# Masking of the second cross-attention on GpSimd, its sum from a column of ones, and the experts' results added and stored in the order of their loads

## The edit

The values get a column of ones, so the product's column 256 is the sum of the masked exponentials. GpSimd compares the scores with the threshold and multiplies. VectorE takes the reciprocal of tile i from PSUM behind the maximum of round 5 of tile i + 1, and adds tile i to x behind the maximum of round 1 of tile i + 2. The turned output goes to the queries' PSUM bank. The experts' additions go in the same order as the gathers (two tiles, first choice, then second choice), in both expert stages, and the last one stores x two tiles at a time from SyncE, in place of the stage that stored all of it.

```diff
 def sorted_experts(...):
...
+        ADDS = [(t, k) for t0 in range(0, TILES, 2) for k in range(SLOTS) for t in (t0, t0 + 1)]
...
-                for t in range(TILES):
-                    for k in range(SLOTS):
-                        i = SLOTS * t + k
-                        pool.indirect_dma_start(yg[:, i, :], None, ys_d,
-                                                bass.IndirectOffsetOnAxis(ap=where[:, k, t:t + 1], axis=0)).then_inc(gathered[i], 16)
+                for t, k in ADDS:
+                    i = SLOTS * t + k
+                    pool.indirect_dma_start(yg[:, i, :], None, ys_d,
+                                            bass.IndirectOffsetOnAxis(ap=where[:, k, t:t + 1], axis=0)).then_inc(gathered[i], 16)
...
+                if out is not None:
+                    flat = out.rearrange("b (s p) d -> p (b s) d", p=P)
+                    for t in range(0, TILES, 2):
+                        sp.wait_ge(x_added, SLOTS * (t + 2))
+                        sp.dma_start(flat[:, t:t + 2, :], x_sb[:, t:t + 2, :]).then_inc(x_stored, 16)
+                    sp.wait_ge(x_stored, 16 * (TILES // 2))
...
-                for k in range(SLOTS):
-                    for t in range(TILES):
-                        i = SLOTS * t + k
-                        dve.wait_ge(gathered[i], 16)
-                        if k:
-                            dve.wait_ge(x_added, t + 1)
-                        dve.scalar_tensor_tensor(out=x_sb[:, t, :], in0=yg[:, i, :], scalar=weight[:, k, t:t + 1],
-                                                 in1=x_sb[:, t, :], op0=ALU.mult, op1=ALU.add).then_inc(x_added, 1)
+                for n, (t, k) in enumerate(ADDS):
+                    i = SLOTS * t + k
+                    dve.wait_ge(gathered[i], 16)
+                    if k:
+                        dve.wait_ge(x_added, ADDS.index((t, 0)) + 1)
+                    dve.scalar_tensor_tensor(out=x_sb[:, t, :], in0=yg[:, i, :], scalar=weight[:, k, t:t + 1],
+                                             in1=x_sb[:, t, :], op0=ALU.mult, op1=ALU.add).then_inc(x_added, 1)
...
 def xattn1(nc, name, c, x_sb, ins):
...
-        vals = sb("vals", [P, 2, KTILES, D])
+        vals = sb("vals", [P, 2, KTILES, D + 1])
...
+            @block.gpsimd
+            def _(pool):
+                last = KEEP - 1 - 8 * (ROUNDS - 1)
+                pool.memset(vals[:, :, :, D:D + 1], 1.0).then_inc(ones_set, 1)
+                for i in range(TILES):
+                    t = i % CH
+                    pool.wait_ge(dstep, (i + 1) * (2 * ROUNDS - 1))
+                    if i:
+                        pool.wait_ge(masked, i)
+                    pool.tensor_scalar(keep[:, :], s_sb[:, t, :], top[:, t, ROUNDS - 1, last:last + 1], None,
+                                       ALU.is_ge).then_inc(kept, 1)
+                    pool.wait_ge(kept, i + 1)
+                    pool.wait_ge(expd, i + 1)
+                    pool.tensor_tensor(att[:, t, :], att[:, t, :], keep[:, :], ALU.mult).then_inc(masked, 1)
...
-                        mm = pe.matmul(OB[:, 0:D], attT[0:r, j, :], vals[0:r, s, j, :],
+                        mm = pe.matmul(OB[:, 0:D + 1], attT[0:r, j, :], vals[0:r, s, j, :],
                                        start=(j == 0), stop=(j == KTILES - 1))
...
-                            mm = pe.transpose(OB[:, D + k * P:D + (k + 1) * P], o_sb[:, k * P:(k + 1) * P], c["ident"][:, :])
+                            mm = pe.transpose(QB[:, k * P:(k + 1) * P], o_sb[:, k * P:(k + 1) * P], c["ident"][:, :])
...
-                        act.copy(oT[:, :], OB[:, D:2 * D]).then_inc(oT_copied, 1)
+                        act.copy(oT[:, :], QB[:, 0:D]).then_inc(oT_copied, 1)
...
+                        if r == 1 and i >= 2:
+                            add(i - 2)
+                        if r == 5 and i:
+                            invert(i - 1)
                         if r + 1 < ROUNDS:
                             step(r, dve.match_replace(work[:, :], top[:, t, r, :], left, -3.0e38))
+
+                def invert(i):
+                    dve.wait_ge(av_done, i + 1)
+                    dve.reciprocal(rtotal[:, i % 2:i % 2 + 1], OB[:, D:D + 1]).then_inc(rtotal_done, 1)
+
+                def add(i):
+                    dve.wait_ge(proj_done, i + 1)
+                    dve.tensor_tensor(x_sb[:, i, :], OB[:, 0:D], x_sb[:, i, :], ALU.add).then_inc(x_added, 1)
...
-                        dve.wait_ge(expd, i + 1)
-                        dve.scalar_tensor_tensor(out=att[:, t, :], in0=s_sb[:, t, :],
-                                                 scalar=top[:, t, ROUNDS - 1, last:last + 1], in1=att[:, t, :],
-                                                 op0=ALU.is_ge, op1=ALU.mult,
-                                                 accum_out=total[:, t:t + 1]).then_inc(masked, 1)
-                        dve.wait_ge(masked, i + 1)
-                        dve.reciprocal(rtotal[:, t:t + 1], total[:, t:t + 1]).then_inc(rtotal_done, 1)
                         if t + 1 < CH:
                             find_largest(b, t + 1)
                         elif more:
                             find_largest(b + 1, 0)
-                        dve.wait_ge(proj_done, i + 1)
-                        dve.tensor_tensor(x_sb[:, i, :], OB[:, 0:D], x_sb[:, i, :], ALU.add).then_inc(x_added, 1)
+                        else:
+                            add(i - 1)
+                            invert(i)
+                            add(i)
...
```

More of the change, by code:

```diff
@@ L523, in _, with sorted_experts @@
                 after(dve.tensor_reduce(weight[:, :, :], wpart[:, :, :, :], AX.X, ALU.add))
-def sorted_experts(nc, name, c, x_sb, where, weight, owner, token, wgu, wdn, w_loaded, func, rows_d, ys_d):
+def sorted_experts(nc, name, c, x_sb, where, weight, owner, token, wgu, wdn, w_loaded, func, rows_d, ys_d, out):
     with ExitStack() as ctx:
@@ L547, in sorted_experts @@
         gathered = [sem(f"gathered{k}") for k in range(SLOTS * TILES)]
-        x_added = sem("x_added")
+        x_added, x_stored = sem("x_added"), sem("x_stored")
+        ADDS = [(t, k) for t0 in range(0, TILES, 2) for k in range(SLOTS) for t in (t0, t0 + 1)]
         with nc.Block() as block:
@@ L673, in _, with ffn @@
                 copy_y(STILES - 1)
-                for k in range(SLOTS):
-                    for t in range(TILES):
-                        i = SLOTS * t + k
-                        dve.wait_ge(gathered[i], 16)
-                        if k:
-                            dve.wait_ge(x_added, t + 1)
-                        dve.scalar_tensor_tensor(out=x_sb[:, t, :], in0=yg[:, i, :], scalar=weight[:, k, t:t + 1],
-                                                 in1=x_sb[:, t, :], op0=ALU.mult, op1=ALU.add).then_inc(x_added, 1)
+                for n, (t, k) in enumerate(ADDS):
[5 more added lines that the diff above has]
+                                             in1=x_sb[:, t, :], op0=ALU.mult, op1=ALU.add).then_inc(x_added, 1)
                 dve.wait_ge(x_added, SLOTS * TILES)
-def ffn(nc, name, c, x_sb, ins, layer, lists):
+def ffn(nc, name, c, x_sb, ins, layer, lists, out=None):
     with ExitStack() as ctx:
@@ L709, in ffn @@
         sorted_experts(nc, name + "_ex", c, x_sb, where, weight, owner, token, wgu, wdn, w_loaded,
-                       ACT.Gelu_apprx_tanh if layer else ACT.Silu, rows_d, ys_d)
+                       ACT.Gelu_apprx_tanh if layer else ACT.Silu, rows_d, ys_d, out)
 HV, HK, DH = 32, 16, 128
@@ L2790, in load @@
             full = KEYS // P
-            sp.dma_start(vals[:, s, 0:full, :], ins["ctx"][b, 0:full * P, :].rearrange("(j p) d -> p j d", p=P)
+            sp.dma_start(vals[:, s, 0:full, 0:D], ins["ctx"][b, 0:full * P, :].rearrange("(j p) d -> p j d", p=P)
                          ).then_inc(ctx_loaded[s], 16)
-            sp.dma_start(vals[0:KEYS - full * P, s, full, :], ins["ctx"][b, full * P:KEYS, :]
+            sp.dma_start(vals[0:KEYS - full * P, s, full, 0:D], ins["ctx"][b, full * P:KEYS, :]
                          ).then_inc(ctx_loaded[s], 16)
@@ L2807, in xattn1 @@
         s_sb = sb("s_sb", [P, 2, KEYS])
-        work = sb("work", [P, KEYS])
+        work, keep = sb("work", [P, KEYS]), sb("keep", [P, KEYS])
         att = sb("att", [P, 2, KEYS])
@@ L2811, in xattn1 @@
         top = sb("top", [P, 2, ROUNDS, 8])
-        negmax, total, rtotal = sb("negmax", [P, 2]), sb("total", [P, 2]), sb("rtotal", [P, 2])
+        negmax, rtotal = sb("negmax", [P, 2]), sb("rtotal", [P, 2])
         o_sb, oT = sb("o_sb", [P, D]), sb("oT", [P, D])
@@ L2816, in xattn1 @@
         QB, OB = ps("QB", [P, 512]), ps("OB", [P, 512])
-        coef_step, coef_act = sem("coef_step"), sem("coef_act")
+        coef_step, coef_act, ones_set, kept = sem("coef_step"), sem("coef_act"), sem("ones_set"), sem("kept")
         q_done, q_ready, scored, s_copied = sem("q_done"), sem("q_ready"), sem("scored"), sem("s_copied")
@@ L2884, in _ @@
                 pe.wait_ge(loaded, 96)
```

(16 more changed lines are left out.)

## What the kernel has to compute

```python
def _L1_xattn_ref(x, ...):                       # x normalised; K_mem = V_mem = ctx (8, 1601, 256)
    Q = (x @ W_qkv.T)[..., :D]
    coef = (alpha * beta_q + (1.0 - alpha) * beta_k) * scale * tau
    scores = coef * jnp.einsum('bsd,bnd->bsn', Q, K_mem)
    scores = scores - jnp.max(scores, axis=-1, keepdims=True)
    thr = jax.lax.top_k(scores, 54)[0][..., -1:]
    scores = jnp.where(scores < thr, -jnp.inf, scores)
    att = jax.nn.softmax(scores, axis=-1)
    return jnp.einsum('bsn,bnd->bsd', att, V_mem) @ W_o.T

def _L1_ffn_ref(x, ...):                         # 8 experts, 2 for each token
    # router: softmax, the two largest, renormalised, times the expert's scale
    h = gelu(xs @ gate[e]) * (xs @ up[e]);  y = h @ down[e]
    return sum over the 2 choices of weight * y
```

## Where the time went without the edit

| what | before |
|---|---|
| time, median of 3 | 4460.29 us |
| the profiled execution: its time; its span | 4465.82 us; 4464.1 us |
| busy: PE, DVE, ACT, POOL | 83%, 67%, 43%, 29% |
| masks of the second cross-attention (L3015), first and last start | 3787.2 and 4191.8 us, 16 of them, so 26.97 us apart on average |
| in 3787 to 4222 us: busy of 435.00 us, DVE; PE | 411.93 us; 277.74 us, granted clock 0.83 |
| idle time of TensorE before the 16 turned attentions (L2871) | 144.7 us, so 9.0 us each, released by the mask of L3015 |
| POOL tensor_tensor of 128x512 f32 (L1157), mean | 1162 ns |
| queries (L2852), their copy (L2927) and the first scores after | start 4016.46, 4018.39 and 4019.17 us |
| 32 waits of the experts' additions (L680) for their gathers, both stages | 71.1 us idle |
| store of x (L78): size, issue to landing | 2048 KB, 7.5 us |

### Profiler output for the unedited kernel

The page is one execution under the profiler, slowest core; times in us unless marked ns, Lnnn a source line. Parts: engine busy times, 40 slices in busy tenths (PEclk is TensorE's granted clock), DMA queues, the critical chain, the costliest instruction groups (busy, mean ns, idle before and its releaser), DMA issues. The chain is left out here.

```text
span 4464.1 us, 78710 instructions
## 1 busy us (share of the span) xinstructions
PE 3717.4 (83%) x30590; PEld 2361.6 (53%) x30590; DVE 2981.2 (67%) x5212; ACT 1912.4 (43%) x3750; POOL 1316.7 (29%) x1289
## 2 busy tenths in 40 slices
PE   6999999929999999999969999997757996666574
PEld 4544444417778778777734444444533453444452
DVE  4799999965555555555457766766327885999632
ACT  3655555514444444444425555555213453222221
POOL 2344444445555555555410000000233000000023
PEclk8999999969999999999979999997778897888777
DMA  3555555544444444444253443431225332111123
GB/s 104 187 185 180 180 180 180 163 151 133 127 131 127 126 128 126 124 128 127 71 148 99 105 109 90 111 91 57 72 79 178 92 88 65 59 59 59 57 77 92
DMA packets 504191, 518.44 MB, mean 116 GB/s; under 512 B 291272, under 2 KB 419792, under 8 KB 484112
## 3 DMA queue, kind: packets, MB, share of 16 engines
q1 hardware_dynamic: 497008, 494.79, 35.9%
q0 software_dynamic: 6816, 18.62, 1.5%
HBM read 334.89 MB, written 178.01 MB: 115 GB/s over the span
## 5 line engine op out<-in xcount | busy, mean ns | idle before, releaser
L2283 ACT ACTIVATE xat_ex<-xat_SC 128x1024 f32<-128x1024 f32 (+1 forms) x416 | 426.1, 1024 | 392.3 <-PE xat_SC L2194 376.9
L1058 DVE SCALAR_TENSOR_TENSOR gdn_f_cv<-gdn_f_PJ,gdn_f_cw,gdn_f_cv 128x510 f32<-128x510 f32 (+2 forms) x768 | 523.9, 737 | 62.0 <-ACT gdn_f_cv L1010 61.9
L946 PE MATMUL gdn_f_PJ<-gdn_f_wq,gdn_xnT 128*64 128x256 f32 x4096 | 486.6, 385 | 48.7 <-DVE gdn_f_cv L1058 35.3
L946 PEld LDWEIGHTS gdn_f_PJ<-gdn_f_wq,gdn_xnT 128*64 128x64 f32 x4096 | 278.3, 137 | 302.4 <-DVE gdn_f_cv L1058 102.5
L2343 DVE TENSOR_SCALAR xat_ex<-xat_ex,xat_high 128x1024 f32<-128x1024 f32 (+1 forms) x416 | 308.2, 750 | 156.0 <-ACT xat_ex L2283 153.9
L1010 ACT ACTIVATE gdn_f_cv<-gdn_f_PJ,gdn_f_cw 128x512 f32<-128x512 f32 x256 | 175.7, 686 | 324.0 <-PE gdn_f_PJ L946 324.0
L2215 PE MATMUL xat_PV<-xat_ex,xat_vv 128*17 128x256 f32 (+1 forms) x3328 | 278.5, 409 | 26.7 <-DVE xat_ex L2343 26.6
L2194 PE MATMUL xat_SC<-xat_qst,xat_kst 96*128 96x256 bf16 (+1 forms) x1664 | 269.5, 287 | 31.1 <-DMA xat_kst<-xat_k_parts 30.9
L2194 PEld LDWEIGHTS xat_SC<-xat_qst,xat_kst 96*128 96x128 bf16 (+1 forms) x1664 | 149.8, 102 | 200.1 <-issue 129.6
L957 PE MATMUL gdn_f_ZB<-gdn_f_wz,gdn_xnT 128*128 128x512 f32 x512 | 253.9, 618 | 0.0
L1485 PE MATMUL gdn_m_bank<-gdn_m_wo,gdn_m_ogT 128*128 128x256 f32 x1024 | 252.1, 390 | 0.7 <-ACT gdn_m_ogT L1592 0.7
(11 more groups left out here) (373 smaller groups left out, 8318.5 us busy)
## 6 DMA issues: line engine op xcount, KB each, us to landing
gdn_kqv_d<-gdn_f_kqv SPq DMA_DIRECT2D x64, 1024.0 KB, 7.2
gdn_m_kqv<-gdn_kqv_d SPq DMA_DIRECT2D x64, 1024.0 KB, 5.2
xat_kst<-xat_k_parts SPq DMA_DIRECT2D x144, 256.0 KB, 5.0
gdn_sz_d<-gdn_f_sz SPq DMA_DIRECT2D x64, 512.0 KB, 3.6
gdn_m_gcb<-gdn_gc_rows SPq DMA_DIRECT2D x128, 256.0 KB, 4.2
gdn_m_sz<-gdn_sz_d SPq DMA_DIRECT2D x64, 512.0 KB, 3.5
xat_k_parts<-xat_parts SPq DMA_DIRECT2D x24, 768.0 KB, 3.6
gdn_f_wq<-in_gdn_wq SPq DMA_DIRECT2D x8, 1536.0 KB, 7.4
```

Source lines behind the costliest of these rows:

```text
L946: mm = pe.matmul(PJ[q % NPJ][64 * m:64 * m + 64, k, :], xnT[:, kt, t0:t0 + 64], wq[:, g % 2, kt, which, m * T:(m + 1) * T], start=(kt == 0 ...
L1058: ins_ = dve.scalar_tensor_tensor(out=cv[:, q % NPJ, :, s:T], in0=PJ[q % NPJ][:, :, 0:T - s], scalar=cw[:, g, e, j:j + 1], in1=cv[:, q % N ...
L2283: act.activation(ex[0:r, g % NE_, :, :], SC[g % 2][0:r, :, :], ACT.Exp, scale=0.25).then_inc(exped, 1)
```

## Timing with the edit

The edit cost 1.9% of the run time.

The changed kernel took 4546.59 us (median of 6 runs, 4539.72 to 4553.89) beside 4460.64 us of the kernel before (median of 6): ratio 1.0193, 95% interval 1.0181 to 1.0204, so 86 us slower. The profiled execution took 4550.58 us, with a span of 4548.9 us.

A forecast was written before the change was run, and what follows sets the result against it. The chain from the late reciprocal to the next scores was to bound the second cross-attention, with VectorE waiting: +63 us there, +18 for TensorE's lower clock, -16 in the expert stages, giving 4525 us, range 4498 to 4556.

The forecast's parts named there:

- the place of one 0.17 us instruction: Second cross-attention: reciprocal behind round 5's maximum, 21.3 us after the next tile's first one, holds back the following tile's scores.
- What VectorE saved: Second cross-attention: masked multiply (1.88 us) and its reciprocal leave VectorE, whose work per tile falls to about 25.2 us.
- The period without the clock: Second cross-attention: 30.0 us per tile, 2.7 more with queries, 31.4 on average; fourteen periods give 62 us.
- The lower clock: Second cross-attention: after about 7 us idle, TensorE starts the chain at half speed, 1 to 2 us per tile, +18.
- The edges: Ends of the second cross-attention: the first two tiles save 4 us, the last mask costs 5.
- The expert stages: Additions following their loads: about -5 us in each of two stages; storing by two tiles and one barrier: -6; together -16.
- GpSimd's masks: Second cross-attention: POOL's mask, priced at about 3.6 us for 1601 columns, is off the path except at the last tile.

## Looking back

### Why the prediction was right, and which of its sizes were off

The prediction said 4525 us with a range of 4498 to 4556, and slower with a chance of 0.93; measured were 4546.59 us. The direction, the mechanism and the range held; four terms of the sum were off.

The main cause, as predicted, is the place of one 0.17 us instruction. The reciprocal of a tile's sum was put behind the maximum of round 5 of the next tile, 21.2 us after that tile's first maximum, while its input was ready about 7 us earlier. TensorE computes the scores of the tile after only behind the scaling by this reciprocal, the turned output and the projection, so VectorE ran out of tiles: 118.4 us of idle time before 14 first maxima, and a period of 33.44 us in place of 26.97, 14 times, +90.6 us. With the reciprocal one round earlier and nothing else changed the kernel took 4484.06 us, 62.5 us less (58 by the ratios to the kernel before, 1.0193 and 1.0064). With only the reciprocal moved to that late place in the kernel before, its mask still on VectorE, it took 4591.44 us beside 4458.13.

What VectorE saved was real and worth little: without the mask (1.88 us) the first interval fell from 26.66 to 24.65 us, but behind it VectorE waited for scores. That is where the expected gain went: into idle time of the engine that was relieved.

**The period without the clock**, from one tile's first maximum to the next one's, was predicted at 31.4 us on average and the rows give the same: 21.19 us to the reciprocal, 0.26 to the scaling, 8.44 at full clock to the last copied score (11.24 with queries), 0.10 to the next maximum, so 30.0 us, and 32.8 in every second period.

**The lower clock** was a term that was too small: 1.3 us per period predicted, 33.44 - 31.4 = 2.0 measured, so 28 us and not 18. TensorE idled for 6.4 to 7.8 us ahead of all these chains but the first. In two of them the granted clock was 0.79 and 0.83, a mixture of the levels of 1.2 and 2.4 GHz; one was read in parts, and had 0.50 up to the projection's end. A matmul of the projection took 655 ns on average where it had taken 405. With the reciprocal two rounds earlier TensorE idled for 0.9 us there, the clock was 1.00 and the projection took 405 ns. The price did not follow the length of the wait: with the reciprocal one round earlier TensorE idled for only 2.4 to 4.1 us, and the chain still lost 1.6 us per period to the clock (projection 640 ns); with the late reciprocal in the kernel before it idled for about 12 us and the chain lost 2.0 (656 ns). The section "HAM oscillation — how this bites in real kernels" of the Trainium skill's page "TensorE: Matmul & The Clock Gate" says the same of bursts of matmuls with long waits between them: each burst starts at the lower clock. The traces agree for the long waits: 0.50 up to the projection's end, and 655 ns in place of 405.

**The edges** were off by a few us. The first tiles saved 2.0 us and not 4, since only one interval lies ahead of the first gated one. The last tile cost 6.3 us and not 5; 0.7 of the difference is that the compare pass on GpSimd had been priced like a multiply, 3.6 us, and took 4.33.

**The expert stages** were given 16 us and brought about 11. The last one came near: 11 were predicted, and from the last gather to the end 18.0 us became 8.1. In the first one 5 us were predicted and 1.5 came. Its additions did end earlier, at 3342.07 us, 3.25 us after the last gather's start, as against 8.3 before, but VectorE then idled for 5.1 us at the barrier between the stages (1.5 before), so the next stage began 8.4 us after the last gather's start in place of 9.8. The step that failed is that VectorE's additions were the last thing that barrier waited for. What holds it instead was not tested and stays open; with these stages' changes alone the next stage again began 8.4 us after the last gather's start. The end of the kernel comes 8.1 us after its last gather's start, about as late; whether the store holds it or the same unknown was not tested either. With these stages' changes alone the kernel's ratio was 0.9975 (0.9965 to 0.9985).

**GpSimd's masks** were called off the path, and in the changed kernel they are: its multiply waited for the exponential, and VectorE's maxima kept their 1829 ns. But that rests on the idle time made by the late reciprocal. With the reciprocal two rounds earlier (4488.63 us) the compare, the multiply, the turning and the values together end about 17 us behind the first maximum of the next tile, and VectorE stalled for 4.1 us per tile inside its rounds. So the best period seen, 29.14 us, is still above the 26.97 of the mask on VectorE: moving the mask put 7.9 us in two passes on the loop from threshold to next scores in place of 1.9 in one. That neither place of the reciprocal reached the time before is shown (4484.06 and 4488.63 beside 4458.13); whether another order of TensorE's work would, with the scores ahead of the projection, was not tried.

### What to carry to other kernels

When an instruction is moved behind others on a busy engine, follow its result round the whole loop: a 0.17 us reciprocal that TensorE's next work stands behind cost 6.5 us per tile, because the engine that was relieved is also the one that feeds on that work. Compare the time from the moved instruction to the engine's next input with what is left of the engine's queue behind it; here 8.4 to 11.2 us against 3.8. An idle stretch of TensorE ahead of such a chain is paid twice, once as itself and once as lower clock in the matmuls behind it, and shortening it may not help: here waits of 2.4 to 4.1 us cost 1.6 us of clock, waits of about 7 and 12 us cost 2.0, and only with 0.9 us the cost was gone.

### What the runs showed of the hardware that was not expected

GpSimd's compare of one 128x1601 f32 operand with a scalar for each partition took 4.33 us (2.7 ns per column), longer than its multiply of two such operands, 3.57 us (2.2 ns per column). The section "Engine selection" of the Trainium skill's page "GPSIMD Engine Reference" calls one-input operations on GpSimd roughly line-rate and puts two-input ones at about twice VectorE's time. The second agrees (3.57 us, where VectorE's pass over two such operands took 1.88); the first does not: here the one-input form was the slower of the two, so the measurement decides.

GpSimd's passes beside VectorE's cost VectorE nothing that can be seen: MAX8 of 1601 columns took 1828 ns alone and 1829 ns in the changed kernel. The 257th column cost nothing visible either: the values' matmuls of 128 rows took 439 ns each after and 452 before, with TensorE's clock not the same in both, and those of 65 rows 379 ns in both.
